# Mixture-of-experts stage of a decoder layer: gather indices, order of the routing work, and the final row sums

**Trace summary.** The page is one execution under the profiler, slowest core; times in us unless marked ns, Lnnn a source line. Parts: engine busy times, 40 slices in busy tenths (PEclk is TensorE's granted clock), DMA queues, the critical chain, the costliest instruction groups (busy, mean ns, idle before and its releaser), DMA issues. The chain is left out here.

```text
span 699.9 us, 13452 instructions
## 1 busy us (share of the span) xinstructions
PE 588.9 (84%) x4296; PEld 373.0 (53%) x4296; DVE 494.6 (71%) x898; ACT 438.2 (63%) x838; POOL 266.6 (38%) x239
## 2 busy tenths in 40 slices
PE   2688999999999999999987557779999999999910
PEld 0344545555555545455442323468888888887400
DVE  3525777796877968879674738866787878776395
ACT  2455666776668666586653432637878777786355
POOL 2111343242333323423223200254666766663373
PEclk9899999999999999999998667989999999999975
DMA  9101010110100100101002001576998999994672
GB/s 309 45 16 47 1 52 10 31 32 16 46 30 0 60 15 30 45 0 31 16 0 106 0 15 60 211 260 181 345 316 305 327 301 324 293 338 127 236 302 105
DMA packets 25280, 87.21 MB, mean 125 GB/s; under 512 B 5214, under 2 KB 5854, under 8 KB 20512
## 3 DMA queue, kind: packets, MB, share of 16 engines
q1 hardware_dynamic: 18592, 68.18, 28.0%
q0 software_dynamic: 6656, 18.62, 8.4%
HBM read 74.20 MB, written 14.42 MB: 127 GB/s over the span
## 5 line engine op out<-in xcount | busy, mean ns | idle before, releaser
L1048 POOL TENSOR_TENSOR q_e<-q_e,qrec 128x512 f32<-128x512 f32 x64 | 66.7, 1042 | 163.0 <-DVE qrec L902 156.6
L1686 DVE SCALAR_TENSOR_TENSOR w_l<-gu_raw,w_h 128x1024 f16<-128x1024 f32 x52 | 61.5, 1222 | 43.2 <-ACT w_h L1431 43.2
L1826 POOL DMA_INDIRECT xg<-x_rows,at_x x52 | 53.7, 1033 | 80.5 <-DVE at_x L1718 48.0
L1834 POOL DMA_INDIRECT y_rows<-ysb,at_y x52 | 70.5, 1356 | 27.1 <-issue 14.9
L897 DVE TENSOR_REDUCE qsum<-q_e 128x8 f32<-128x512 f32 x64 | 43.3, 677 | 26.2 <-ACT q_e L684 25.9
L692 ACT ACTIVATE x_q<-px 128x512 f32<-128x512 f32 x64 | 38.0, 594 | 37.8 <-PE pf L513 25.6
L500 PE MATMUL px<-ident,q_e 128*128 128x128 f32 x256 | 43.8, 297 | 18.4 <-POOL q_e L1048 18.1
L664 ACT ACTIVATE k_e<-pk,kmx 128x512 f32<-128x512 f32 x64 | 44.1, 689 | 23.5 <-DVE kmx L879 23.2
L684 ACT ACTIVATE q_e<-q_e 128x512 f32<-128x512 f32 x64 | 40.3, 630 | 28.9 <-DVE q_e L892 28.9
L1431 ACT ACTIVATE w_h<-gu_raw 128x1024 f16<-128x1024 f32 x52 | 51.9, 1046 | 0.3 <-issue 0.3
L500 PEld LDWEIGHTS px<-ident,q_e 128*128 128x128 f32 x256 | 29.6, 148 | 38.2 <-POOL q_e L1048 25.9
(11 more groups left out here) (276 smaller groups left out, 1519.8 us busy)
## 6 DMA issues: line engine op xcount, KB each, us to landing
gu_raw<-wgu_dram SPq DMA_DIRECT2D x26, 1024.0 KB
dn_raw<-wdn_dram SPq DMA_DIRECT2D x26, 512.0 KB, 6.5
y_at<-y_rows SPq DMA_DIRECT2D x3, 1024.0 KB, 16.8
xt_st<-xt_dram SPq DMA_DIRECT2D x8, 256.0 KB, 2.7
ctx_st<-ctx_dram SPq DMA_DIRECT2D x8, 256.0 KB, 2.6
x_st<-x_dram SPq DMA_DIRECT2D x8, 256.0 KB, 2.7
ctxt_st<-ctxt_dram SPq DMA_DIRECT2D x8, 256.0 KB, 2.7
x_rows<-xres SPq DMA_DIRECT2D x8, 256.0 KB, 2.0
```

The source lines that it names most:

```text
L1048: pool.tensor_tensor(q, q, qrec[:, u, :].unsqueeze(2).to_broadcast([128, XH, XD]), ALU.mult).then_inc(s_qnorm, 1)
L1686: dve.scalar_tensor_tensor(w_l[:, s, lo:hi], gu_raw[:, s, lo:hi], WS, w_h[:, s, lo:hi], ALU.mult, ALU.subtract).then_inc(s_gul, 1)
L1826: pool.indirect_dma_start(xg[0:LANES, q], None, x2_rows, bass.IndirectOffsetOnAxis(ap=at_x[0:LANES, q:q + 1], axis=0)).then_inc(s_ldx[q], 16)
L1834: pool.indirect_dma_start(y_rows, bass.IndirectOffsetOnAxis(ap=at_y[0:LANES, q:q + 1], axis=0), ysb[0:LANES, q], None, bounds_check=B * S ...
```

**Timings so far.**

| what | before |
|---|---|
| median of three runs | 703.43 us |
| the profiled execution | 701.79 us, span 699.9 us |
| mean granted TensorE clock | 0.937 of full speed |
| busy share of the span: TensorE, VectorE, ScalarE, GpSimd | 84%, 71%, 63%, 38% |
| granted clock 475 to 646 us (blocks) | 1.00, TensorE busy 171.0 of 171 us |
| granted clock 669 to 700 us (end) | 0.56, TensorE busy 0.0 us |

**Task.**

```python
x = x.reshape(-1, 512)                          # 1024 tokens, f32
scores = sigmoid(x @ gate_w.T) + bias
topk_w, topk_idx = top_k(scores, 4)
topk_w = topk_w / (sum(topk_w, axis=-1, keepdims=True) + 1e-20)
cw = sum(one_hot(topk_idx, 16) * topk_w[..., None], axis=1)
g = einsum('th,eih->eti', x, Wg)                # I = 256
u = einsum('th,eih->eti', x, Wu)
zw = silu(g) * u * cw.T[:, :, None]
out = einsum('eti,ehi->th', zw, Wd)
out = out + silu(x @ Sg.T) * (x @ Su.T) @ Sd.T  # shared expert
x = layernorm(x + out)
```

**Patch.** The first three blocks get their expert from a table of three columns instead of two, and the third block's weights are loaded by it; the table of all owners (route(3)) is built inside block 0. The first gathers read their indices from eight columns that are written once. The shared tile 1 is multiplied behind the count matmuls; shared tiles 1 and 3 and the first transposes get other PSUM banks; the splits, additions and down-weight split around block 0 are reordered. At the end the rows of y from the third on (from the second on for tiles 2 to 7) are summed by TensorE in f32 with diagonal matrices of the weights as one operand, on top of the shared expert's product in the same PSUM bank for LATE tiles; VectorE adds the bank to xres. ScalarE's scaling and GpSimd's additions are gone, and wk is computed behind the blocks.

```diff
-SEL_STEP, ROWS_STEP, LANE_STEP, TABLES_STEP, PAIRS_STEP, ROW_Y_STEP, OWNER_STEP = 9, 23, 30, 32, 35, 40, 43
+SEL_STEP, ROWS_STEP, LANE_STEP, TABLES_STEP, PAIRS_STEP, ROW_Y_STEP, OWNER_STEP = 9, 19, 26, 28, 31, 36, 39
...
+        GUP = [pgu[:, 0], pgu[:, 1], pgu[:, 0], py[:, 1]] + [pgu[:, 0], pgu[:, 1]] * 2
...
-        first_e = sb("first_e", [128, 2, E])
-        first_f = sb("first_f", [128, 2])
-        first_i = sb("first_i", [128, 2], mybir.dt.int32)
-        at_x = sb("at_x", [128, 2 * SUBS], U32)
+        first_e = sb("first_e", [128, 3, E])
+        first_f = sb("first_f", [128, 3])
+        first_i = sb("first_i", [128, 3], mybir.dt.int32)
+        at_x = sb("at_x", [128, 4 * SUBS], U32)
...
+        XT0 = [pa[:, 0:512], pa[:, 1024:1536]]
...
-        KTH = [pa[0:LANES, TILES * k:TILES * k + TILES] for k in range(TOPK - 1)]
+        ON_DVE = [2, 2] + [1] * 6
+        ON_PE = [(t, k) for t in range(PAIRS) for k in range(ON_DVE[t], TOPK)]
+        DVE_ROWS = [sum(ON_DVE[:t]) for t in range(PAIRS + 1)]
+        DIAG = [m[:].rearrange("p i k e -> p (i k e)")[:, 128 * j:128 * j + 128] for m in (mask, pick) for j in range(4)]
+        DIAG += [owner[:].rearrange("p b e -> p (b e)")[:, 128 * j:128 * j + 128] for j in range(4)]
+        DIAG += [earlier[:].rearrange("p a e -> p (a e)")[:, 128 * j:128 * j + 128] for j in range(2)]
+        DIAG += [m[:].rearrange("p i e -> p (i e)") for m in (place, sig)]
+        DIAG += [m[:].rearrange("p c t -> p (c t)")[:, 128 * j:128 * j + 128] for m in (bg, bz) for j in range(3)]
+        SUMS = [pk[:, 0:512], pk[:, 512:1024], pf[:], pa[:, 512:1024], px[:, 0:512], px[:, 512:1024], pa[:, 0:512], pa[:, 1024:1536]]
+        KTH = [pk[0:LANES, TILES * k:TILES * k + TILES] for k in range(TOPK - 1)]
...
                 def load_first(b):
                     e = sp.value_load(first_i[0:1, b:b + 1], min_val=0, max_val=E - 1)
-                    sp.dma_start(gu_raw[:, b], d["wgu"][bass.ds(e * 128, 128)]).then_inc(s_ldgu[b], 16)
-                    sp.dma_start(dn_raw[:, b], d["wdn"][bass.ds(e * 128, 128)]).then_inc(s_lddn[b], 16)
+                    sp.dma_start(gu_raw[:, b % 2], d["wgu"][bass.ds(e * 128, 128)]).then_inc(s_ldgu[b % 2], 16)
+                    if b < 2:
+                        sp.dma_start(dn_raw[:, b], d["wdn"][bass.ds(e * 128, 128)]).then_inc(s_lddn[b], 16)
...
                 load_first(0)
                 load_first(1)
-                sp.wait_ge(s_route, OWNER_STEP)
-                n = pairs_of_blocks(sp)
                 sp.wait_ge(s_gul, 2)
                 sp.wait_ge(s_ldx[2 * SUBS - 1], 16)
                 sp.sem_inc(s_passed_sp, 1)
-                load_gu(2, 0)
+                load_first(2)
+                sp.wait_ge(s_route, OWNER_STEP)
+                n = pairs_of_blocks(sp)
                 with sp.Fori(0, n - 2) as p:
                     pair(p, 0)
...
                 def sh_project(i):
                     pe.wait_ge(h_zl, i + 1)
-                    if i >= 2:
+                    if i == 1:
+                        pe.wait_ge(h_z, 4)
+                    if i in (2, 3):
                         pe.wait_ge(s_acc, i - 1)
+                    to = py[:, i % 2, :] if i in EARLY else SUMS[i]
                     for n, (x, w) in enumerate(((z_h, sh_h), (z_h, sh_l), (z_l, sh_h))):
                         for c in range(2):
-                            mm = pe.matmul(py[:, i % 2, :], x[:, i % 2, c, :], w[:, 2048 + 512 * c:2560 + 512 * c],
-                                           start=(n == 0 and c == 0), stop=(n == 2 and c == 1))
+                            mm = pe.matmul(to, x[:, i % 2, c, :], w[:, 2048 + 512 * c:2560 + 512 * c],
+                                           start=(n == 0 and c == 0), stop=(i in EARLY and n == 2 and c == 1))
                     mm.then_inc(h_y, 1)
                 pe.wait_ge(s_shl, 3)
...
                 sh_products(0)
-                sh_products(1)
                 pe.wait_ge(s_tab, 48)
...
                 mm.then_inc(s_pos, 1)
+                sh_products(1)
                 sh_turn(0)
-                pe.wait_ge(s_route, ROWS_STEP)
-                sh_turn(1)
                 sh_products(2)
                 sh_products(3)
...
                 mm.then_inc(s_ids, 1)
+                pe.wait_ge(s_route, ROWS_STEP)
+                sh_turn(1)
+                pe.wait_ge(h_z, 3)
                 for k in range(1, TOPK):
...
                 pe.wait_ge(s_route, ROW_Y_STEP)
                 pe.wait_ge(s_ldx[0], 16)
-                turn_x(0, 0)
-                pe.wait_ge(h_zl, len(EARLY))
+                turn_x(0, 0, XT0)
+                sh_project(2)
                 pe.wait_ge(s_ldx[1], 16)
-                turn_x(0, 1)
-                sh_project(2)
+                turn_x(0, 1, XT0)
                 sh_project(3)
...
+                for t in range(PAIRS):
+                    pe.wait_ge(s_diag, ON_PE.index((t, TOPK - 1)) + 1)
+                    pe.wait_ge(s_yg[t], 16)
+                    for k in range(ON_DVE[t], TOPK):
+                        mm = pe.matmul(SUMS[t], DIAG[ON_PE.index((t, k))], YT[t][:, H * k:H * k + H],
+                                       start=(k == ON_DVE[t] and t in EARLY), stop=(k == TOPK - 1))
+                    mm.then_inc(s_rows, 1)
...
                 sh_split(0)
-                sh_split(1)
                 sh_silu(2)
                 act.wait_ge(s_put, 1)
...
                 split_gu(0, 0)
+                split_gu(0, 1)
...
+                sh_split(1)
                 sh_split(2)
                 sh_split(3)
-                split_gu(0, 1)
                 for sub in range(SUBS):
                     act.wait_ge(s_xt, sub + 1)
-                    split_x(0, sub)
+                    split_x(0, sub, XT0)
...
-                def scale_rows(t):
-                    for k in (2, 3):
-                        act.wait_ge(s_yg[t], 16)
-                        row = YT[t][:, H * k:H * k + H]
-                        act.activation(row, row, ACT.Copy, scale=wk[:, t, k:k + 1]).then_inc(s_scaled, 1)
-
...
                     if part == 1:
-                        step(dve.tensor_reduce(total[:], top[:, :, 0:TOPK], AX.X, ALU.add))
-                        step(dve.tensor_scalar(total[:], total[:], 1e-20, None, ALU.add))
-                        step(dve.reciprocal(total[:], total[:]))
-                        step(dve.tensor_tensor(wk[:], top[:, :, 0:TOPK], total[:].unsqueeze(2).to_broadcast([128, PAIRS, TOPK]), ALU.mult))
                         step(dve.tensor_copy(count_h[:], count[:]))
-
-
                         sh_gate(0)
-                        sh_gate(1)
                         dve.wait_ge(s_pos, 1)
                         step(dve.tensor_scalar(blocks[:], pa[:, 512:512 + E], 1.0 / BLOCK, 0.5 - 0.5 / BLOCK, ALU.mult, ALU.add))
...
                 route(1)
+                sh_gate(1)
                 sh_low(0)
-                sh_low(1)
                 sh_gate(2)
                 dve.wait_ge(s_ids, 1)
-                step(dve.tensor_scalar(at_x[0:LANES], pa[0:LANES, 1024:1024 + 2 * SUBS], -1.0, 0.0, ALU.add, ALU.max))
+                step(dve.tensor_scalar(at_x[0:LANES], pa[0:LANES, 1024:1024 + 4 * SUBS], -1.0, 0.0, ALU.add, ALU.max))
                 step(dve.tensor_scalar(ids[0:LANES], pa[0:LANES, 1024:1024 + TILES], -1.0, 0.0, ALU.add, ALU.max))
                 assert steps == TABLES_STEP
                 sh_gate(3)
+                sh_low(1)
                 route(2)
-                route(3)
-                dve.wait_ge(s_guh, 1)
-                split_gu(0, 0)
                 sh_add(0)
                 sh_low(2)
                 sh_add(1)
+                dve.wait_ge(s_guh, 1)
+                split_gu(0, 0)
                 sh_low(3)
-                dve.wait_ge(s_guh, 2)
-                split_gu(0, 1)
-
-                def split_x(h, sub):
...
-                            if not (last == 2 or last == 1 and h == 1):
+                                split_x(1 - h, sub, XT)
+                            if first and h == 0:
+                                split_dn(p, h)
+                                route(3)
+                            if not (first and h == 0 or last == 2 or last == 1 and h == 1):
                                 stage_x(1 - h, b + 3)
...
-                    split_x(0, sub)
+                    split_x(0, sub, XT0)
+                dve.wait_ge(s_guh, 2)
+                split_gu(0, 1)
                 sh_add(2)
                 sh_add(3)
-                stage_x(0, 2)
                 pair(0, True, False, 0)
...
                 def add_rows(t):
-                    for k in (0, 1):
+                    for k in range(ON_DVE[t]):
                         dve.wait_ge(s_yg[t], 16)
                         if k:
-                            dve.wait_ge(s_add, 2 * t + 1)
-                        else:
+                            dve.wait_ge(s_add, DVE_ROWS[t] + k)
+                        elif t in EARLY:
```

(117 more changed lines are left out.)

**Forecast.** The prediction took the two stretches around the middle loop, where TensorE is always busy for about 170 us, to set the gain: 7 us at the entry plus 3.5 at the end, 10.5 in all, so 693 us; range 688.5 to 697.5.

**After the run.** Change in run time: -2.3%.

The changed kernel takes 687.41 us, the median of four runs (685.5 to 688.1), against 703.67 us before (703.35 to 704.1): a ratio of 0.977, 95% interval 0.975 to 0.979.

A forecast was written before the change was run, and what follows sets the result against it.

The forecast's parts named there:

- The direction: Whole kernel: faster, with chance 0.9; within 0.2% 0.04, slower 0.06.
- both places: The stretches before and behind the middle loop: 7 us gained at the first, 3 to 4 at the second.
- the entry: Up to the third block: first block's matmuls about 3 us sooner, then about 4 us more, 7 in all.
- the row sums: Behind the blocks: less VectorE work per late tile, about 2.5 us each, and TensorE products; gain 3 to 4 us.
- the last sum: End of the kernel: the last tile would be summed near 687 us instead of 691.1.
- 22 products: Behind the shared tiles: TensorE's added f32 products take about 19.5 us, starting near 667 us.
- the forecast's own row: Profile row behind the product estimate at the end: four products of that shape took 3.70 us.
- The feared fall of TensorE's clock in the products: End: half clock during the 22 products adds 19 us, ending near 711 us; chance of a slower kernel 0.06.
- the second part: First to third block: early indices avoid the 7.83 us gather wait; about 4 us gained after giving some back for the table.

**Why the prediction was wrong.**

The direction and both places were right; the size was not: 16.3 us came where 10.5 were forecast, 693 us forecast and 687.41 measured. The main cause of the measured outcome is a sum of two halves that the trace separates, 16.4 us from stage B's first matmul on: 8.7 us at the entry of the blocks, where TensorE no longer waits for a shared tile's split (2.51 us) and for the third block's gathers (1.32 and 1.23 us) and no longer works at half its clock behind these waits, and 7.7 us behind the blocks, where the row sums moved from VectorE, ScalarE and GpSimd to TensorE and GpSimd's closing drain left the end. The kernel before with the new end alone took 695.46 us, which shows that the second half stands by itself (from the last block to the end 41.86 us, as in the changed kernel). Of the 5.9 us that the forecast is short by the trace, 3.4 are a missing term, 1.7 the entry and 0.8 the row sums.

1. The step that failed is a missing term: what follows the last sum. The forecast moved the last sum from 691.1 to 687 us and let the end of the kernel move with it. But GpSimd closes its program with a drain of 9.7 to 10.1 us in every trace here, and before the change it began at 689.8 us, with the last of GpSimd's row additions, and ended at 699.7, although SyncE had seen the last store at 696.4. Taking GpSimd off the end made this drain start at 644.9 us, out of sight. The stretch from the last sum to the end fell from 8.8 to 5.4 us: 3.4 us that no term held; from the last sum to the last store, as SyncE sees it, nearly the same time passes (5.3 and 5.2 us). The changed kernel with one useless GpSimd addition behind the last sum took 692.92 us, and its trace was 4.8 us longer from stage B's start, with a drain of 9.88 us from 680.8 to 690.7. So this cause is shown, and it is the largest part of the error.

2. The row sums themselves, forecast at 3 to 4 us, brought 4.3: the shared tiles end 1.5 us sooner behind the last block, the sums behind them take 19.6 us instead of 22.4. TensorE's 22 products ran from 661.2 to 680.1 us at a granted clock of 1.00, near the 19.5 us that were forecast, and set the pace. (By the forecast's own row, four products in 3.70 us, 22 make 20.35.) On VectorE a pair of row additions takes 1.60 us after the change, where GpSimd is idle (at 657.72 us), against 2.79 before beside GpSimd's additions. The Trainium skill, SBUF — State Buffer, section "Who interferes with whom", says that a VectorE instruction with two inputs in SBUF contends with a GpSimd instruction that reads SBUF. By that rule, the trace agrees (1.60 against 2.79 us). The feared fall of TensorE's clock in the products did not come (693 and 19 us would have made 712, not 711).

3. The entry, forecast at 7 us, brought 8.7, and the reason was right in part. About 3 us were forecast up to the first block (3.8 came) and about 4 from there to the third (4.8 came). The forecast gave the second part to gather indices that are ready early, and gave back some of 1.9 us for the table of all blocks' owners, now built inside block 0, the first block; its own numbers, 19.2 less two steady blocks of 7.3 and less 1.9, would have made 2.7, not about 4. In the changed kernel the gathers do leave ahead of the weight loads, as it said, but the indices alone are not what this needs: with VectorE's index copies put back alone the blocks ended only 0.7 us later, and the third block's gathers were not waited for. With the owner table put back ahead of the first block alone they ended 0.6 us later: there it costs 1.6 us, inside block 0 only 1.0. What the forecast missed is that the late table also holds back a load: the request of the fourth block's weights comes 10 us behind that of the third, and late gathers pass between them. With both put back the blocks ended 3.25 us later, and TensorE waited for gathers again (0.75 us at the third block, 1.4 at the fourth). Either one is enough to keep the third block's gathers out of the fourth block's weight load; the forecast saw one. It also counted the waiting alone: before, two groups of six matmuls behind the late gather took 2.56 us each at half the clock, where 1.30 and 1.29 are usual. The Trainium skill, Trainium Kernel Development and Optimization, section "Key Constraints", says that transfers asked for from SyncE's and GpSimd's queues run on the same 16 DMA engines and interleave. The traces agree: before, the second gather, issued at 460.60 us into a stretch where the DMA share was 0.88 to 1.03, held the chain for 7.83 us; after, the same two gathers, issued at 452.50 and 453.72 us where the share from 452 to 456 us is 0.32, landed in 3.1 and 3.2 us.

4. The other 5.5 us of the entry stay with copies and table both put back. By subtraction they belong to the rest of the diff's order: the counts ahead of a shared tile (the indices are ready 1.3 us earlier from stage B's start), the transposes in banks of their own, the first block's start without the 2.51 us wait, a down-weight split that no longer runs beside the third block's first gather, and a clock that does not fall to 0.50 behind a dry TensorE. These were not taken apart from each other.

Three things stay open: what each part of item 4 is worth, and two about the drain. Why GpSimd's drain lasts near 10 us wasn't tried, nor whether a wait alone, without an addition, delays it. And taking GpSimd off the last two tiles alone, in the kernel before, gave no gain by the medians (702.96 us, ratio 0.998 to 1.003): in its trace the drain no longer set the end, but VectorE's extra rows took 1.5 of the 3.3 us that it gave.

**What to carry to other kernels.**

Look at what each engine does between its last useful instruction and the end of the span: an engine with a long closing drain should get its last work early, and a change that takes it off the end can be worth more than its instructions. A small transfer on the path should be looked at together with the large ones asked for around it; to delay a large one can be as good as to advance the small one. Where a trace starts late in a part that the change leaves alone, count from the first instruction that the change can reach.

**What the runs showed of the hardware.**

GpSimd's closing drain lasted 9.72 to 10.13 us in eight traces, the running last instruction included, whether it began 41 us ahead of the end of the span or set that end; SyncE's took 7 ns, VectorE's 0.25 us, ScalarE's 1.16 us. Most GpSimd gather records around the first blocks take 0.92 us. Records that began while VectorE split weights took longer, and four of them ended 0.8 us behind the end of a split: 3.38 us before (456.92 to 460.30, the last of three splits ends at 459.50), 1.12 after (to 462.02, behind 461.24), 2.25 with the index copies put back (to 458.19, behind 457.40) and 4.99 with the copies and the owner table put back (to 469.44, behind 468.65). One that began 0.2 us ahead of a split took 0.92 (after, 452.50). So the issue of a gather can itself be held up; that VectorE's splits hold it is read from these coincidences and not shown by a run of its own.
